# Sums of four scan steps at once, and experts' inputs gated on GpSimd instead of their outputs on VectorE

## The chip, the cores and the metric

One core of a Trainium2 chip runs the whole program, all 32 samples. The metric is the device time of one execution in microseconds (us), the median of three runs. The engines are TensorE (PE; its weight loads are PEld), VectorE (DVE), ScalarE (ACT), GpSimd (POOL) and SyncE (SP), which here issues all DMAs.

## The reference

The input is x, 32 samples of 128 channels by 64 by 22. It is cut here to what the change touches.

```python
# layer 0: x = x + LN(concat(fwd, bwd) @ fuse_w.T), on GroupNorm(x); each direction is a Mamba block:
def step(h, inp):                      # 22 positions of each of 64 rows, 256 channels, 16 states
    dt_l, B_l, C_l, u_l = inp
    dA = jnp.exp(dt_l[:, :, None] * A)
    h = dA * h + (dt_l * u_l)[:, :, None] * B_l[:, None, :]
    y = jnp.einsum('bds,bs->bd', h, C_l)
    return (h, y)
y = (y + xc * Dp) * jax.nn.silu(z)
# layer 1: t = t + attention(LN(t)), additive scores with tanh; then the experts:
router_probs = jax.nn.softmax(x @ router_w + router_b, axis=-1)       # 8 experts
top_p, top_i = jax.lax.top_k(router_probs, 2)
top_p = top_p / jnp.sum(top_p, axis=-1, keepdims=True)
expert_out = jnp.einsum('bnd,edc->bnec', x, expert_w) + expert_b
gathered = jnp.take_along_axis(expert_out, top_i[..., None], axis=2)
t = t + jnp.einsum('bnk,bnkc->bnc', top_p, gathered)
```

## The kernel before, in words

A sample is 1408 tokens, 11 tiles of 128, in blocks of 3, 4 and 4 (`BLOCKS`). `body` works on two samples; it is called once to prepare, once for the first pair, in a loop for the other fifteen pairs, and once for what is left. Each call ends with a barrier of all engines. Within a body the attention and the experts of one sample run while the scans of the next go on.

**The scans.** A sample has 6 units (3 chunks of 21 or 22 rows, 462 or 484 columns, by 2 directions), a unit has 16 steps (`NG`), and a step has 16 channels by 16 states on 128 partitions in two parts (`NSH`). Thus there are 3072 steps, and for each:

- SP loads two steps' rows of dt and of du, each repeated 8 times over the partitions, from the DRAM tensor `hand` into RR (`load`, L739), into one of two buffers;
- ACT makes the decay (`exp`, L869), POOL makes DBU = RR x BR (`dbu`, L819), into one of two buffers each;
- DVE runs two scans (`scan`, L1196) and one product with CR into the ring HC (`con`, L1206);
- PE sums over states with selection matrices (`add`, L1013), 4 matmuls with 32 output columns each for two steps, into one PSUM bank; the first of each half unit is preceded by a matmul with `diag` (L1007). `place` says which of the four column groups of PE a step uses; eight successive steps use groups 0, 1, 2, 3, 0, 1, 2, 3. When a half unit (8 steps) is summed, DVE gates it (`gate`, L1218).

HC has four buffers (`NHC`), and contraction K waits for the sum of the pair that held its buffer. For each unit there is also the convolution (`x1`, L1025 and L1026, two halves), the projections, dt (`dt1`, L1048), and two stores into `hand` (L709) and one into `hand_bc` (L716), from which BR and CR are loaded (L725).

**The experts** (`moe` m, one per block, 96 in all, 352 tiles). Gates LP come from DVE, rank on POOL, and are transposed on PE into PT (8 x tokens; `pt`, `ptc`). For each tile of 128 tokens PE multiplies the tokens X3T by the weights of four experts at a time (`ex`, L1137, 704 of them, token-major); DVE multiplies each result by its gates into PR (`exv`, L1334); PE adds T12, the eight gated results and the bias, by matmuls with the identity (`out`, L1149, L1151, L1152); ACT copies the result (L978), and SP stores a block (`so`, L747). PR is one buffer, and CMP and CMQ, the ranks' scratch, lie in it.

**What sets the order.** `plan` lists every piece of work with its engine, a duration in us, a due time in steps and what it follows; `arrange` plays it through, always giving a free engine the ready piece that is due first, and the resulting list per engine is what each engine executes, in that order, with semaphore waits. An entry of SP is followed by 2.0 us until its data count as there (`lag`). No engine passes over an instruction that waits. PSUM banks 5 to 7 are given out by the same plan.

## Time and profile before

| | |
|---|---|
| median of 3 runs | 14240.08 us (14231.45 to 14250.35) |
| profiled execution | 14341.0 us, its span 14339.3 us |
| granted TensorE clock, mean | 0.918 of 2.4 GHz |
| DVE busy | 12341.6 us |
| PE busy | 12027.7 us |
| ACT busy | 11469.6 us |
| POOL busy | 8912.1 us |
| DMA | 1947.72 MB, mean 136 GB/s |

Busy time is the union of an engine's instructions; the share of the span says how much room it has, and the idle time in front of a group of instructions, with who ended it, says what it lacked. A f32 matmul appears as two instructions of PE. Waits of SP's queue are for the DMAs that it issues in order.

### The profile page before, as it was taken

The page shows a single profiled execution, that of the slowest core. Times are in us where ns is not written, and L with a number is a line of the kernel's source. Part 1 is how long each engine was busy: PE and PEld are TensorE (multiplying, and loading weights), DVE is VectorE, ACT ScalarE, POOL GpSimd, SP SyncE. Part 2 cuts the span into 40 slices and gives each one's busy share as a digit, 9 for nine tenths or more (in the row PEclk, how much of TensorE's full clock was granted, in tenths as well). Part 3 has the DMA queues.
Part 4 walks back from the last instruction along what each step waited for, and adds up shares of the span by engine and source line. Part 5 has one row for each costly group of instructions (what it writes and reads, how often), then busy time and mean ns, then how long its engine had stood idle before and what let it go on. Part 6 is the DMA issues. An engine that isn't in the chain of part 4 may idle for free. (4 is left out here: it accounts for less than half of the span.)

```text
span 14339.3 us, 193682 instructions
## 1 busy us (share of the span) xinstructions
PE 12027.7 (84%) x60268; PEld 4906.6 (34%) x60268; DVE 12341.6 (86%) x16437; ACT 11469.6 (80%) x21393; POOL 8912.1 (62%) x5847
## 2 busy tenths in 40 slices
PE   5888888888888888888888888888888888888887
PEld 1333333333333333333333333333333333333333
DVE  6888888888988889888898898888888988888884
ACT  3877878788888778887788887788877878788786
POOL 5666666666666666666666666666666666666663
PEclk7999999999999999989999999999999999999998
DMA  4544444444444444444444444444444444444442
GB/s 131 142 132 139 137 138 141 135 140 136 141 138 136 137 136 142 140 138 137 135 139 137 136 139 136 139 138 138 140 131 139 137 138 143 134 139 136 139 139 63
DMA packets 1102839, 1947.72 MB, mean 136 GB/s; under 512 B 79156, under 2 KB 1080813, under 8 KB 1101679
## 3 DMA queue, kind: packets, MB, share of 16 engines
q1 hardware_dynamic: 1101678, 1933.98, 46.5%
q8 instruction: 517, 8.47, 0.3%
q14 instruction: 644, 5.27, 0.1%
HBM read 1713.50 MB, written 220.21 MB: 135 GB/s over the span
## 5 line engine op out<-in xcount | busy, mean ns | idle before, releaser
L819 POOL TENSOR_TENSOR DBU<-RR,BR 128x924 f32<-128x924 f32 (+1 forms) x3072 | 6704.2, 2187 | 4484.7 <-DVE ps L1196 2923.7
L1196 DVE TENSOR_TENSOR_SCAN ps<-ps,DBU 128x484 f32<-128x484 f32 (+1 forms) x6144 | 6735.4, 1127 | 985.5 <-POOL DBU L819 658.3
L927 ACT ACTIVATE THS<-GR,FC 128x512 f32<-128x512 f32 (+6 forms) x10752 | 5732.8, 597 | 424.8 <-PE ps L1061 371.6
L869 ACT ACTIVATE ps<-RR,aneg 128x484 f32<-128x484 f32 (+1 forms) x6144 | 3796.7, 642 | 1380.1 <-DVE HC L1206 778.9
L1061 PE MATMUL ps<-THS,w2b 128*32 128x512 f32 (+8 forms) x21504 | 2825.9, 531 | 885.7 <-ACT THS L927 650.9
L1206 DVE TENSOR_TENSOR HC<-ps,CR 128x924 f32<-128x924 f32 (+1 forms) x3072 | 3481.4, 1133 | 86.8
L1013 PE MATMUL ps<-HC,sel 128*32 128x484 f32 (+1 forms) x12288 | 3113.2, 630 | 264.6 <-DVE HC L1206 262.7
L1013 PEld LDWEIGHTS ps<-HC,sel 128*32 128x32 f32 x12288 | 718.2, 119 | 2271.9 <-issue 1615.0
L1025 PE MATMUL ps<-XP,w_conv 128*128 128x462 f32 (+1 forms) x3088 | 1369.6, 586 | 43.6 <-PEq L1367 31.1
L1061 PEld LDWEIGHTS ps<-THS,w2b 128*32 128x32 f32 x21504 | 604.1, 113 | 2170.0 <-ACT THS L927 1160.9
L1137 PE MATMUL ps<-ew,X3T 128*128 128x512 f32 x1408 | 808.1, 659 | 101.4 <-ACT PT L973 39.2
L1025 PEld LDWEIGHTS ps<-XP,w_conv 128*128 128x128 f32 x3088 | 572.6, 195 | 813.2 <-issue 748.9
L1151 PE MATMUL ps<-ident,PR 128*128 128x128 f32 x5632 | 687.9, 275 | 0.0
L886 ACT ACTIVATE TH<-ps 128x462 f32<-128x462 f32 (+1 forms) x772 | 421.3, 546 | 317.1 <-PE ps L1026 258.1
L1151 PEld LDWEIGHTS ps<-ident,PR 128*128 128x128 f32 x5632 | 658.7, 192 | 0.0
L1075 PE MATMUL ps<-XH,EX 128*128 128x129 f32 x4224 | 581.8, 288 | 67.3 <-POOL EX L844 40.1
L1075 PEld LDWEIGHTS ps<-XH,EX 128*128 128x128 f32 x4224 | 514.6, 196 | 256.4 <-issue 162.0
L935 ACT ACTIVATE EX<-ps,b2c 128x512 f32<-128x512 f32 (+3 forms) x672 | 391.0, 582 | 181.9 <-PE ps L1061 180.7
L1334 DVE TENSOR_TENSOR PR<-ps,LP 128x512 f32<-128x512 f32 x704 | 475.8, 678 | 67.2 <-PE ps L1137 52.7
L844 POOL TENSOR_TENSOR EX<-EX,above 128x128 f32<-128x128 f32 x352 | 161.4, 459 | 576.4 <-ACT EX L935 575.9
L1007 PE MATMUL ps<-XC,diag 128*128 128x462 f32 (+1 forms) x768 | 461.7, 687 | 60.7 <-DVE G L1218 60.5
L826 POOL TENSOR_TENSOR DT<-DT,SP 128x462 f32<-128x462 f32 (+1 forms) x386 | 448.9, 1186 | 38.8 <-ACT SP L916 38.5
(131 smaller groups left out, 10974.3 us busy)
## 6 DMA issues: line engine op xcount, KB each, us to landing
RR<-hand SPq DMA_DIRECT2D x4096, 231.0 KB
RR<-hand SPq DMA_DIRECT2D x2056, 242.0 KB
BR<-hand_bc SPq DMA_DIRECT2D x256, 231.0 KB
CR<-hand_bc SPq DMA_DIRECT2D x256, 231.0 KB
hand<-DT SPq DMA_DIRECT2D x128, 462.0 KB, 7.0
hand<-SP SPq DMA_DIRECT2D x128, 462.0 KB, 7.9
BR<-hand_bc SPq DMA_DIRECT2D x130, 242.0 KB
CR<-hand_bc SPq DMA_DIRECT2D x130, 242.0 KB
```

The source lines that it names most:

```text
L819: pool.tensor_tensor(DBU[:, K % 2, :, 0:w], RR[:, K // 2 % 2, 1, g % 2, 0:w].unsqueeze(1).broadcast_to([P, NSH, w]), BR[:, u % 2, :, 0:w], ...
L869: act.activation(ps[:, DA_BANK + K % 2 * NSH + j, 0:w], RR[:, K // 2 % 2, 0, g % 2, 0:w], ACT.Exp, scale=aneg[:, d, HALF * hb + 2 * t + pa ...
L927: act.activation(THS[:, t % RING, 0:width(p, q)], GR[:, start_of(p, q):edges(p)[1]], ACT.Tanh, bias=FC[:, 16 * kt + 4 * q + r:16 * kt + 4 ...
L1013: last = pe.matmul(ps[32 * t:32 * t + 32, Y_BANK, 0:w], sel[:, par, :], HC[:, (2 * b + i) % NHC, j, 0:w], start=False, stop=(2 * r + i) % ...
L1025: pe.matmul(o, w_conv[:, d, t, h * P:(h + 1) * P], taken(d, c, t), start=(t == 0), stop=False)
L1061: pe.matmul(ps[32 * q:32 * q + 32, S, at:at + L], w2b[:, r, :], THS[:, (t + q) % RING, 0:L], start=(r == 0), stop=(r == 3), skip_group_che ...
L1075: last = pe.matmul(ps[:, A, 0:P + 1], EX[:, at:at + P], XH[:, kt, :], start=(kt == 0), stop=(kt == it))
L1137: pe.matmul(ps[:, A, 0:4 * P], X3T[:, k * P:(k + 1) * P], ew[:, 4 * e:4 * e + 4, :].rearrange("p e n -> p (e n)"), start=True, stop=True). ...
L1151: pe.matmul(o, PR[:, e, :], ident[:, :], start=False, stop=False)
L1196: dve.tensor_tensor_scan(a, a, DBU[:, K % 2, j, 0:w], 0.0, ALU.mult, ALU.add).then_inc(scan_done, 1)
L1206: dve.tensor_tensor(HC[:, K % NHC, :, 0:w], ps[:, DA_BANK + K % 2 * NSH:DA_BANK + K % 2 * NSH + NSH, 0:w], CR[:, u % 2, :, 0:w], ALU.mult) ...
L1334: dve.tensor_tensor(PR[:, 4 * e:4 * e + 4, :], ps[:, bank_of[("ex", m, k, e)], 0:4 * P].rearrange("p (e n) -> p e n", e=4), LP[:, k, 4 * e ...
```

## The change

HC gets a fifth buffer and the sum takes four steps at once (`QUAD`): 8 matmuls with one wait, 768 times instead of 1536. Contraction K now waits for the sum that holds step K-5.

The experts are turned round. The gates PT are stored to a DRAM tensor (`gs`), and for each tile one DMA reads 8 rows of 128 gates back, repeated over all 128 partitions, into PR (`gl`, 512 KB). POOL multiplies PR in place by X3T, the tile's inputs, for all eight experts at once (`gx`). PE then multiplies each expert's weights by its gated inputs and adds them in PSUM (`out`). `ex` and `exv` are gone, and their PSUM banks with them.

To make room for the fifth buffer the single-row tiles `cb`, `ones` and `lnb` move to partition 64 of tiles that exist (`w_dt`, `CP`, and `lnb_`, which is new).

```diff
-    NHC = 4
+    NHC = 5
+    QUAD = 4
+    ROW1 = 64
...
+        cb, ones, lnb = w_dt[ROW1:ROW1 + 1, :, :], CP[ROW1:ROW1 + 1, :], lnb_[ROW1:ROW1 + 1, :]
+        hand_g = nc.dram_tensor("hand_g", [2, EXPERTS, PW], F32, kind="Internal").ap()
...
-                            K >= NHC and ("add", (K - NHC) // 2) or None)
+                            K >= NHC and ("add", (K - NHC) // QUAD) or None)
...
-                            add(("add", b), "pe", 1.6 + 0.95 * half, 2 * b + 1.8, ("con", 2 * b + 1),
+                            add(("add", b), "pe", 1.8 + 0.95 * half, QUAD * b + 3.8, ("con", QUAD * b + QUAD - 1),
...
+                    add(("gs", m), "sp", 1.0, at + 5.5, ("ptc", m))
...
+                        add(("gl", m, k), "sp", 2.5, at + 6 + 3.5 * k, ("gs", m), k and ("out", m, k - 1) or None, k and ("gl", m, k - 1) or None)
+                        add(("gx", m, k), "pool", 2.4, at + 7 + 3.5 * k, ("gl", m, k), ("x3c", m))
+                        add(("out", m, k), "pe", 2.8, at + 8 + 3.5 * k, ("gx", m, k), frees=("outc", m, k))
...
+                        if what == "gs":
+                            m = key[1]
+                            a, L = cols(moes[m])
+                            sp.wait_ge(pt_ev, m + 1)
+                            if m >= 2:
+                                sp.wait_ge(ld_g, 16 * moe_n[m - 1])
+                            sp.dma_start(hand_g[m % 2, :, 0:L], PT[:, 0:L]).then_inc(st_g, 16)
+                        if what == "gl":
+                            _, m, k = key
+                            sp.wait_ge(st_g, 16 * (m + 1))
+                            if moe_n[m] + k:
+                                sp.wait_ge(out_ps, moe_n[m] + k)
+                            sp.dma_start(PR[:, :, :], hand_g[m % 2, :, k * P:(k + 1) * P].unsqueeze(0).broadcast_to([P, EXPERTS, P])
+                                         ).then_inc(ld_g, 16)
...
+                        if what == "gx":
+                            _, m, k = key
+                            i = moe_n[m] + k
+                            pool.wait_ge(ld_g, 16 * (i + 1))
+                            pool.wait_ge(x3t_ev, m + 1)
+                            pool.tensor_tensor(PR[:, :, :], PR[:, :, :], X3T[:, k * P:(k + 1) * P].unsqueeze(1).broadcast_to([P, EXPERTS, P]),
+                                               ALU.mult).then_inc(gx_done, 1)
...
-                            pe.wait_ge(hc_done, 2 * b + 2)
+                            pe.wait_ge(hc_done, QUAD * (b + 1))
                             for j in range(NSH):
-                                for i in range(2):
-                                    h, t, par = place(2 * r + i)
+                                for i in range(QUAD):
+                                    h, t, par = place(QUAD * r + i)
                                     last = pe.matmul(ps[32 * t:32 * t + 32, Y_BANK, 0:w], sel[:, par, :],
...
-                        if what == "ex":
-                            _, m, k, e = key
-                            A = claim(key)
-                            pe.wait_ge(x3t_ev, m + 1)
-                            pe.matmul(ps[:, A, 0:4 * P], X3T[:, k * P:(k + 1) * P],
-                                      ew[:, 4 * e:4 * e + 4, :].rearrange("p e n -> p (e n)"), start=True,
-                                      stop=True).then_inc(ex_ps, 1)
...
-                            pe.wait_ge(ex_ev, 2 * (moe_n[m] + k + 1))
+                            pe.wait_ge(gx_done, moe_n[m] + k + 1)
...
                             for e in range(EXPERTS):
-                                pe.matmul(o, PR[:, e, :], ident[:, :], start=False, stop=False)
+                                pe.matmul(o, ew[:, e, :], PR[:, e, :], start=False, stop=False)
...
-                            dve.tensor_tensor(PR[:, 4 * e:4 * e + 4, :],
-                                              ps[:, bank_of[("ex", m, k, e)], 0:4 * P].rearrange("p (e n) -> p e n", e=4),
-                                              LP[:, k, 4 * e:4 * e + 4].unsqueeze(2).broadcast_to([P, 4, P]),
-                                              ALU.mult).then_inc(ex_ev, 1)
```

The plan gives every engine a new order. PE before, in the body of the loop, around one tile's experts (L1137 is `ex`, L1149 to L1152 `out`, L1013 a sum, L1061 scores):

```order
L1137 MATMUL ps<-ew,X3T 128x512 [waits x3t_ev,out_ev]
L1013 MATMUL ps<-HC,sel 32x462 [waits hc_done]
L1013 MATMUL ps<-HC,sel 32x462 x3
L1137 MATMUL ps<-ew,X3T 128x512 [waits x3t_ev,exp_done]
...
L1149 MATMUL ps<-ident,T 128x128 [waits pt_ev,t2_done,ex_ev]
L1151 MATMUL ps<-ident,PR 128x128 x8
L1152 MATMUL ps<-PT,eb 128x128
```

PE after, in the body of the loop at a tile's experts (L1164 are the expert matmuls, L1027 and L1033 the sum, L1095 the attention's weighted sums):

```order
L1027 MATMUL ps<-XC,diag 128x462 [waits xc_ready,g_done]
L1033 MATMUL ps<-HC,sel 32x462 [waits hc_done]
L1033 MATMUL ps<-HC,sel 32x462 x7
L1162 MATMUL ps<-ident,T 128x128 [waits pt_ev,t2_done,gx_done,cp_ready]
L1164 MATMUL ps<-PR,ew 128x128 x8
L1165 MATMUL ps<-PT,eb 128x128
```

The sum is eight matmuls behind one wait, and `out` has the wait for POOL's `gx_done` where two `ex` stood ahead of it. A body with scans has 48 sums in place of 96.

SP after, in the first body with scans, in a block of four tiles (L738 is a load of RR, L753 `gl`, L708 the stores of dt and du for the next unit):

```order
L753 DMA PR<-hand_g 128x8x128 [waits out_ps,st_g]
L738 DMA RR<-hand 128x1x484 [waits dbu_done]
L738 DMA RR<-hand 128x1x484
L738 DMA RR<-hand 128x1x484 [waits da_ready]
L738 DMA RR<-hand 128x1x484
...
L708 DMA hand<-DT 128x2x462 [waits dt_marked]
L708 DMA hand<-SP 128x2x462 [waits du_ready]
L738 DMA RR<-hand 128x1x462 [waits da_ready,st_dt]
L738 DMA RR<-hand 128x1x462
L753 DMA PR<-hand_g 128x8x128 [waits out_ps,st_g]
```

Before, no DMA of the experts stood there but the store of a whole block; now each tile has one that waits for the PE matmuls of the tile before it, with the loads of RR behind it.

POOL after, in the body of the loop, in a block of four tiles (L832 is `dbu`, L840 `gx`, L864 the mask):

```order
L832 TENSOR_TENSOR DBU<-RR,BR 128x2x462 [waits scan_done]
L840 TENSOR_TENSOR PR<-PR,X3T 128x1024 [waits x3t_ev,ld_g]
L832 TENSOR_TENSOR DBU<-RR,BR 128x2x462 [waits scan_done,ld_du0,ld_b0]
L832 TENSOR_TENSOR DBU<-RR,BR 128x2x462 [waits scan_done]
L832 TENSOR_TENSOR DBU<-RR,BR 128x2x462 [waits scan_done,ld_du1]
L864 TENSOR_TENSOR EX<-EX,above 128x128 [waits exp_done]
L832 TENSOR_TENSOR DBU<-RR,BR 128x2x462 [waits scan_done]
L840 TENSOR_TENSOR PR<-PR,X3T 128x1024 [waits x3t_ev,ld_g]
```

Where POOL had only DBUs and masks, a `gx` now stands after every few DBUs, and waits for its DMA in that place.

## Rows read from the trace of the kernel before

**Rows 1.** The page: busy time, share and instructions of each engine; the DMA queue's share.

```profile
PE 12027.7 (84%) x60268; PEld 4906.6 (34%) x60268; DVE 12341.6 (86%) x16437; ACT 11469.6 (80%) x21393; POOL 8912.1 (62%) x5847
...
q1 hardware_dynamic: 1101678, 1933.98, 46.5%
```

**Rows 2.** Groups by line of the whole span: busy us, mean ns, idle time before.

```profile
L1196 DVE TENSOR_TENSOR_SCAN ps<-ps,DBU 128x484 f32<-128x484 f32 (+1 forms) x6144 | 6735.4, 1127 | 985.5 <-POOL DBU L819 658.3 <-ACT ps L869 324.5
L819 POOL TENSOR_TENSOR DBU<-RR,BR 128x924 f32<-128x924 f32 (+1 forms) x3072 | 6704.2, 2187 | 4484.7 <-DVE ps L1196 2923.7 <-DMA RR<-hand 1169.3 <-issue 358.9
...
L1206 DVE TENSOR_TENSOR HC<-ps,CR 128x924 f32<-128x924 f32 (+1 forms) x3072 | 3481.4, 1133 | 86.8
...
L1137 PE MATMUL ps<-ew,X3T 128*128 128x512 f32 x1408 | 808.1, 659 | 101.4 <-ACT PT L973 39.2 <-DVE PR L1334 20.5 <-DVE XC L1227 11.3
...
L1334 DVE TENSOR_TENSOR PR<-ps,LP 128x512 f32<-128x512 f32 x704 | 475.8, 678 | 67.2 <-PE ps L1137 52.7 <-issue 10.6
```

**Rows 3.** Waits of DVE over the span: total us, times, longest.

```profile
DVE ps L1196 <- POOL DBU L819: 658.3, 220, 33.4
DVE ps L1196 <- ACT ps L869: 324.5, 260, 5.0
DVE rc L1250 <- PE ps L1075: 266.5, 103, 42.9
DVE T L1268 <- PE ps L1095: 174.5, 66, 9.2
DVE OB L1282 <- PE ps L1109: 80.4, 69, 3.6
...
DVE G L1218 <- PE ps L1013: 65.7, 59, 2.8
```

**Rows 4.** Timeline of PE: start us, us, operation, count, at three places.

```profile
4338.40 3.35 PE L1025 MATMUL ps<-XP,w_conv 128*128 128x462 f32 x8
...
4341.67 1.04 PE L1026 MATMUL ps<-ones,cb 1*128 1x462 f32 x2
...
6002.80 1.75 PE L1013 MATMUL ps<-HC,sel 128*32 128x462 f32 x8
...
14229.54 1.06 PE L1061 MATMUL ps<-THS,w2b 128*32 128x512 f32 x8
```

**Rows 5.** Waits of POOL, and of SP's DMA queue, over the span.

```profile
POOL DBU L819 <- DVE ps L1196: 2923.7, 1788, 5.8
...
POOL DBU L819 <- DMA RR<-hand: 1169.3, 286, 10.5
...
SPq L739 <- POOL DBU L819: 4216.3, 1045, 9.2
...
SPq L739 <- DMA hand<-DT: 754.0, 189, 9.3
SPq L725 <- DMA hand_bc<-CP: 725.5, 181, 7.6
```

**Rows 6.** Window in the set-up (last: DMA share, GB/s); `hand_bc` stores (L716) to landing.

```profile
9.00:11.50 2.50, 0.00 (x0) 0.00 (x0) 0.00 (x0) 0.00 (x0) 1.67 (x8) 1.00 0.86 249
...
DMA to landing us min/median/max: 1.6/5.8/8.1
```

**Rows 7.** Timeline of PE: one tile's experts at the very end.

```profile
14319.24 1.98 PE L1137 MATMUL ps<-ew,X3T 128*128 128x512 f32 x4
14322.11 0.46 PE L1149 MATMUL ps<-ident,T 128*128 128x128 f32 x2 [0.89 <-issue]
...
14324.29 0.48 PE L1152 MATMUL ps<-PT,eb 8*128 8x128 f32 x2
14324.70 1.98 PE L1137 MATMUL ps<-ew,X3T 128*128 128x512 f32 x4
```

**Rows 8.** Windows: us, busy and count of PE, PEld, DVE, ACT, POOL; PEclk, DMA share, GB/s.

```profile
6045.00:6049.00 4.00, 2.99 (x10) 0.87 (x8) 3.90 (x6) 4.00 (x9) 2.15 (x1) 1.00 0.52 153
14140.00:14290.00 150.00, 111.02 (x687) 49.46 (x688) 19.12 (x70) 119.78 (x238) 15.48 (x21) 0.80 0.03 9
```

68 lines of the change are left out of this document (26 added, 42 removed).

## The prediction

> **What bounds the kernel now.** I read the busy shares first. VectorE (DVE) is busy 12341.6 of 14339.3 us (86%), TensorE (PE) 84%, ScalarE 80%, GpSimd (POOL) 62% [rows 1]: no engine is idle for long, and DVE stands nearest to its span. What I take from the groups by line is DVE's load: 6144 scans and 3072 contractions are busy 6735.4 + 3481.4 = 10217 us [rows 2], so a step needs about 3.3 us of DVE, while 3072 steps in 14.3 ms run at 4.6 us each. The rest is DVE's other work and 1.99 ms of idle time. The waits of DVE say who ends that idle time: 658.3 us DBU from POOL, 324.5 us the exponentials from ScalarE, and in the four rows on PE together 587 us (266.5 + 174.5 + 80.4 + 65.7) [rows 3]. So the scan chain on DVE is the bound, and it is stopped in small pieces by all its suppliers. An edit gains what it takes off DVE, plus a share of the waits; it loses what it puts in front of a DBU, an exponential or a load of RR.
>
> **The experts' evictions leave DVE.** The 704 products of gate and expert output take 475.8 us, and DVE stood idle 67.2 us before them [rows 2]. Both go, because nothing on DVE takes their place: **-543 us**.
>
> **PE.** The 704 expert matmuls go, 808.1 us [rows 2]. The eight matmuls of `out` stay eight of the same size, with the operands exchanged: 0. A sum over two steps is 4 matmuls (8 rows of the profile, since an f32 matmul is two) in 1.75 us; four scores, which lie on four different column groups, take 1.06 us at 512 columns [rows 4]. Four steps of one quad lie on four column groups too, so 8 matmuls should take about 2 x 1.06 x 462/512 = 1.9 us where two sums took 3.5: 768 x 1.6 = 1.2 ms less work. Together about 2.0 ms, 17% of PE's busy time. PE is not the bound, so this only shortens waits behind its queue: of the 587 us [rows 3] the bounds are 0 and all of it. The largest of them, `rc`, has one wait of 42.9 us, a chain and not a queue; so I take a fifth, near PE's own reduction: **-120 us**.
>
> **The new ring of HC.** The contraction of step 4b+5 waits for the sum of steps 4b to 4b+3. Between the end of contraction 4b+3 and that of 4b+5 there are two pairs of scans and one contraction, 2.13 + 1.12 + 2.13 = 5.4 us at the barest pace; before, a ring of four with pairs left one step more, and DVE was idle only 86.8 us before contractions [rows 2]. A quad of 1.9 us fits, but behind one half of the convolution (3.35 + 1.04 us [rows 4]) it comes 0.9 us late. Bounds: 0, and 768 x 0.9 = 690 us if it always stood so; PE's order mostly places the sum first, so near the lower end: **+50 us**.
>
> **The new work of POOL.** `gx` multiplies 128 x 1024 values; by DBU's 924 to 968 values in 2187 ns [rows 2] it takes 2.4 us, 352 times: 853 us on POOL, whose share goes from 62 to 68%. What may hide it is POOL's wait for the scan, 2923.7 us in 1788 waits, 1.6 us each [rows 5]; even at DVE's bare pace of 3.3 us a step, one `gx` between two DBUs costs nothing: a DBU may start when the scan two steps back ends and is needed 4.4 us later (contraction, two scans, contraction), takes 2.2 and has 2.2 to spare, and a `gx` ahead makes it 2.4 + 2.2 - 3.3 = 1.3 us late. Bounds: 0 and 853 us. I take 0 and leave the rest to a rival, because in the new order of POOL one or more DBUs stand between any two `gx`, except in the last body.
> The same product costs 1133 ns on DVE for 924 values and 2187 ns on POOL, 1.9 times as much [rows 2]. The Trainium skill's GPSIMD Engine Reference (Engine selection) advises VectorE for an elementwise product of two tiles, POOL being about twice as slow; the trace agrees. Added up by that rule alone the change would lose, 853 us put in for 476 taken out; but the rows say DVE has 14% idle and POOL 38%.
>
> **The new DMAs.** SP issues 96 stores of gates (`gs`), 352 loads (`gl`) of 512 KB in 512-byte pieces, and they stand among the loads of RR in SP's one queue. A load's transfer is bounded by the set-up phase, where such a tile and others moved at 249 GB/s and 0.86 of all engines [rows 6]: 512 KB takes 2.1 us. With issue and landing I estimate 3.5 to 4.5 us in all; the store is like that of `hand_bc`, 5.8 us to landing [rows 6]. `gl` waits for that landing and for the `out` before it, and while SP waits, no load of RR is issued. The rows show what such standing costs: SP waited 725.5 us in 181 waits for `hand_bc` and 754.0 us in 189 for `hand` [rows 5], and the exponentials, which need the loads behind, made DVE wait 324.5 us [rows 3]. That is 324.5/370 = 0.88 us of DVE for each such wait. For 96 + 352 new waits: **+390 us**. Bounds: 0, and 448 x 4.0 us (the whole wait) = 1.8 ms.
>
> **Edges.** At the very end nothing covers the experts. A tile there takes 5.46 us (14319.24 to 14324.70) [rows 7]; after, 3.5 + 2.4 + 2.7 = 8.6. Four tiles and the store of gates, 5.8: **+18 us**. The ones and bias rows on partition 64 have the same columns as before: 0. So have the sixteen body ends, each with a barrier: 0, since `gx` of the last block stands ahead of the last DBUs.
>
> **Sum.** 14341 - 543 - 120 + 50 + 390 + 18 = 14136 us for the profiled execution. The median of the runs is 0.993 of that execution (14240.08/14341.0), so 14037, said as **14035 us**, 1.4% less.
>
> **Rivals.**
> (B) **PE was the master.** Half the 587 us of waits go, the ring and `gl` never hold anything, only the 96 stores cost their 0.88: 14341 - 543 - 294 + 84 + 18 = 13606, times 0.993: **13510**. For it: PE at 84% and so many of DVE's rows that end in PE. Against: every engine's order is written out, so a faster PE mostly waits for its next supplier.
> (C) **POOL stands at `gx` with the DBUs behind it: slower.** Here `gl` lands later than the order supposes: the plan counts 4.5 us, a landing like `hand_bc`'s is 5.8 [rows 6], so POOL waits 1.3 us, then works 2.4, and has 1.6 of cover: 2.1 us each, 732 us. Sum 14341 - 543 - 120 + 732 + 84 + 50 + 18 = 14562, times 0.993: **14460**. It decides from 1.5 us a `gx` on (543 + 120 - 84 - 50 - 18 = 511 us over 352). For it: POOL already waits 1169.3 us for loads of RR in 286 waits [rows 5], and DVE's largest wait is for POOL. Against: two thirds of POOL's waits are for the scan, not for data.
> (D) **The loads take it back: no change.** While only RR is loaded, the DMA share stands at 0.52 and not near 1 [rows 8], as if half the engines carried it. The mean of 46.5% [rows 1] would then be 93% of that half, and `gl`, which loads all, adds 352 x 0.86 x 2.1 us = 636 us to it, one for one. 14341 - 543 - 120 + 636 + 18 = 14332, times 0.993: **14231**. Against: SP waited 4216.3 us for POOL to free RR [rows 5], so loads are asked for late and not served late. The Trainium skill's DMA: Bandwidth & Descriptors (Rules for kernel authors) says that a leading broadcast of c copies confines a DMA to c engines and that 128 partitions outermost use all sixteen; RR has eight copies in front and `gl` 128. The share of 0.52 agrees.
> The clock is no rival of its own: with PE 74% busy the granted clock was 0.80 of 2.4 GHz [rows 8], over the whole execution, at 84%, 0.918; PE at 70% of the span and 0.80 would need 12028 - 2000 = 10000 us x 0.918/0.80 = 11500 us, still less than now.
>
> **Chances.** Forecast 0.45, (B) 0.15, (C) 0.28, (D) 0.12. The range 13500 to 14480 leaves out what lies below half of (B) and beyond (C)'s time. A measurement of this kernel can tell 0.2% (28 us) from no change. Faster: most of the forecast, all of (B), some of (D): 0.64. Same: 0.1. Slower: (C) and a little of the forecast: 0.26.
>
> **What would show it.** DVE busy near 11866 us, PE near 10000, POOL near 9770. Right: DVE's waits for PE shorter, those for ScalarE larger by some 400 us with SP standing at the gates' loads; the sums' 16 rows of a quad in about 1.9 us. (B): no wait grows. (C): DBU or `gx` ended by DMA PR, and DVE's wait for POOL grown by over 500 us. (D): waits for DMA RR grown on POOL and ScalarE alike, with the share above 0.55. The ring would show as idle time before the contraction, ended by PE. Wrong in any case: DVE busy unchanged, or a quad that takes 3.5 us.

## The result, and the profile after

The changed kernel takes **14545.15 us** (median of 4 runs, 14506.32 to 14572.75) where the kernel before took 14242.12 in the same session (14231.45 to 14250.35): ratio **1.0207**, 95% interval 1.0183 to 1.0231. It is slower by 2.1%; the forecast was 1.4% faster, and its range ended at 14480. The profiled execution is the slowest of the four: span 14571.0 us, 14572.75 with what lies around it, granted clock 0.825 in place of 0.918.

The page of the changed kernel: busy us, share and instructions of each engine, then the DMA queue.

```profile
PE 10994.1 (75%) x58860; PEld 4892.0 (34%) x58860; DVE 12056.1 (83%) x15733; ACT 11484.5 (79%) x21393; POOL 9715.3 (67%) x6198
...
q1 hardware_dynamic: 1469294, 2120.00, 50.1%
```

Against [rows 1] DVE lost 285.5 us of work, not 475.8, and its idle time in the span grew from 1998 to 2515 us: 517 - 285 = 232, the growth of the span. By rows the idle time grew before the scans (+287), the gate (+148), the contraction (+78), XC (+75) and T (+39), and shrank before `rc` (-89) and OB (-41), and by the 67 us that had stood before the evictions. PE lost 1033.6 us of work.

Its groups by line (busy us, mean ns | idle before, and what ended it):

```profile
L832 POOL TENSOR_TENSOR DBU<-RR,BR 128x924 f32<-128x924 f32 (+1 forms) x3072 | 6685.2, 2183 | 3265.2 <-DVE ps L1209 1869.9
L1209 DVE TENSOR_TENSOR_SCAN ps<-ps,DBU 128x484 f32<-128x484 f32 (+1 forms) x6144 | 6710.6, 1127 | 1272.6 <-POOL DBU L832 759.5
...
L1219 DVE TENSOR_TENSOR HC<-ps,CR 128x924 f32<-128x924 f32 (+1 forms) x3072 | 3479.5, 1134 | 164.6 <-PE ps L1033 79.6
L1033 PE MATMUL ps<-HC,sel 128*32 128x484 f32 (+1 forms) x12288 | 1666.4, 662 | 306.4 <-DVE HC L1219 306.4
...
L840 POOL TENSOR_TENSOR PR<-PR,X3T 128x1024 f32<-128x1024 f32 x352 | 829.8, 2358 | 709.8 <-DMA PR<-hand_g 707.2
```

The scan, the DBU and the contraction take what they took [rows 2]. The scans' idle time is up from 985.5 to 1272.6 us, the contraction's from 86.8 to 164.6. `gx` takes its 2.4 us, but POOL stands another 709.8 us before it.

Waits of DVE (us in total, times, longest):

```profile
DVE ps L1209 <- POOL DBU L832: 759.5, 373, 32.4
DVE ps L1209 <- ACT ps L889: 506.9, 321, 10.7
DVE T L1281 <- PE ps L1115: 213.3, 68, 9.2
DVE G L1231 <- PE ps L1033: 213.1, 95, 6.7
DVE rc L1263 <- PE ps L1095: 179.5, 71, 72.3
...
DVE HC L1219 <- PE ps L1033: 79.6, 50, 3.1
...
DVE OB L1295 <- PE ps L1129: 38.6, 28, 3.6
```

Beside [rows 3]: the scans' wait for POOL +101, for ScalarE +182, the gate's wait for the sum (G) +147, and 80 us of waits of the contraction for the ring that were not there.

Waits of the others in the changed kernel (us in total, times, longest); POOL's:

```profile
POOL DBU L832 <- DVE ps L1209: 1869.9, 1258, 6.3
POOL DBU L832 <- DMA RR<-hand: 1166.4, 351, 10.1
POOL PR L840 <- DMA PR<-hand_g: 707.2, 254, 10.7
```

PE's, before `out`:

```profile
PE ps L1162 <- issue: 532.1, 144, 8.2
```

SP's, in its DMA queue:

```profile
SPq L738 <- POOL DBU L832: 3136.9, 941, 10.8
...
SPq L752 <- PE ps L1165: 499.6, 187, 12.4
...
SPq L747 <- ACT PT L993: 334.1, 63, 59.1
...
SPq L753 <- DMA hand_g<-PT: 199.7, 48, 6.5
```

POOL waits 1054 us less for the scan than in [rows 5] (2923.7 before); in its place stand 803 us more of work and 707 us of waiting for gates' loads, 254 times, 2.8 us each. SP stands at the gates' DMAs 298 times, 1033 us in all: L752 is a load that waits for the `out` before it, L747 the store, L753 the load that waits for the store. The first row of PE's `out` stands 532.1 us; the view names no releaser there, but it is `gx` that it waits for, as the next view shows. Section 6 of the page has the load's landing, in us from issue:

```profile
PR<-hand_g SPq DMA_DIRECT2D x352, 512.0 KB, 6.7
```

**One place where it goes wrong.** The timeline from 9826 to 9849 us: start, us, engine, line, operation, count, [idle before]. SP's rows:

```profile
9827.22 0.30 SPq L747 DMA_DIRECT2D hand_g<-PT  x1
9833.49 0.38 SPq L753 DMA_DIRECT2D PR<-hand_g  x1
9833.91 11.85 SPq L738 DMA_DIRECT2D RR<-hand  x8
```

POOL's:

```profile
9833.27 2.20 POOL L832 TENSOR_TENSOR DBU<-RR,BR 128x924 f32<-128x924 f32 x1 [1.52 <-DVE ps L1209]
9840.11 2.35 POOL L840 TENSOR_TENSOR PR<-PR,X3T 128x1024 f32<-128x1024 f32 x1 [4.65 <-DMA PR<-hand_g]
9842.42 4.24 POOL L832 TENSOR_TENSOR DBU<-RR,BR 128x924 f32<-128x924 f32 x2
```

PE's:

```profile
9833.65 1.76 PE L1033 MATMUL ps<-HC,sel 128*32 128x462 f32 x16
9835.23 1.04 PE L1081 MATMUL ps<-THS,w2b 128*32 128x512 f32 x8
9842.56 0.77 PE L1162 MATMUL ps<-ident,T 128*128 128x128 f32 x2 [6.29 <-issue]
```

DVE's:

```profile
9839.56 1.12 DVE L1219 TENSOR_TENSOR HC<-ps,CR 128x924 f32<-128x924 f32 x1
9844.59 2.14 DVE L1209 TENSOR_TENSOR_SCAN ps<-ps,DBU 128x462 f32<-128x462 f32 x2 [3.92 <-POOL DBU L832]
```

SP issues the gates' store at 9827.22 and their load 6.3 us later, when the store has landed. The load lands 6.6 us after its issue, at 9840.1. POOL, next in its order, has stood 4.65 us for it; then `gx`, then the DBU, and the scan has stood 3.92 us. PE stood 6.29 us at `out` from the moment that it had nothing else ahead of it, since `out` takes its turn in PE's order too. How much of the scans' idle time is of this kind? By the records of the instructions, 563 of the 1157 us that stand before the first scan of a DBU stand where that DBU comes first or second behind a `gx`. Before the change all first scans together had 942.

PE's first row also shows a step that held: the 16 rows of a quad took 1.76 us (9833.65). Over the whole span PE's sums take 1666.4 us where they took 3113.2.

### The profile page after: what moved, and what is told of

It is laid out like the page before. It is cut to its first block and busy times, and to the rows that moved or that the text cites. A ratio compares the mean times of both kernels' runs of the same rounds, so it can differ in the third digit from the quotient of the medians.

```text
span 14571.0 us, 190286 instructions
## 1 busy us (share of the span) xinstructions
PE 10994.1 (75%) x58860; PEld 4892.0 (34%) x58860; DVE 12056.1 (83%) x15733; ACT 11484.5 (79%) x21393; POOL 9715.3 (67%) x6198
## 3 DMA queue, kind: packets, MB, share of 16 engines
q1 hardware_dynamic: 1469294, 2120.00, 50.1%
## 5 line engine op out<-in xcount | busy, mean ns | idle before, releaser
L832 POOL TENSOR_TENSOR DBU<-RR,BR 128x924 f32<-128x924 f32 (+1 forms) x3072 | 6685.2, 2183 | 3265.2 <-DVE ps L1209 1869.9
L1209 DVE TENSOR_TENSOR_SCAN ps<-ps,DBU 128x484 f32<-128x484 f32 (+1 forms) x6144 | 6710.6, 1127 | 1272.6 <-POOL DBU L832 759.5
L1081 PE MATMUL ps<-THS,w2b 128*32 128x512 f32 (+8 forms) x21504 | 2715.0, 579 | 1391.1 <-ACT THS L947 1280.2
L1219 DVE TENSOR_TENSOR HC<-ps,CR 128x924 f32<-128x924 f32 (+1 forms) x3072 | 3479.5, 1134 | 164.6 <-PE ps L1033 79.6
L1033 PE MATMUL ps<-HC,sel 128*32 128x484 f32 (+1 forms) x12288 | 1666.4, 662 | 306.4 <-DVE HC L1219 306.4
L1045 PE MATMUL ps<-XP,w_conv 128*128 128x462 f32 (+1 forms) x3088 | 1513.1, 637 | 153.5 <-ACT EX L955 93.8
L840 POOL TENSOR_TENSOR PR<-PR,X3T 128x1024 f32<-128x1024 f32 x352 | 829.8, 2358 | 709.8 <-DMA PR<-hand_g 707.2
L1033 PEld LDWEIGHTS ps<-HC,sel 128*32 128x32 f32 x12288 | 431.3, 124 | 1419.8 <-issue 899.4
L1164 PE MATMUL ps<-PR,ew 128*128 128x128 f32 x5632 | 890.0, 326 | 0.0
L1164 PEld LDWEIGHTS ps<-PR,ew 128*128 128x128 f32 x5632 | 863.9, 242 | 0.0
L1095 PE MATMUL ps<-XH,EX 128*128 128x129 f32 x4224 | 682.2, 322 | 104.9 <-POOL EX L864 85.8
L1095 PEld LDWEIGHTS ps<-XH,EX 128*128 128x128 f32 x4224 | 619.5, 229 | 288.9 <-issue 190.4
L1162 PE MATMUL ps<-ident,T 128*128 128x128 f32 x704 | 202.3, 376 | 601.7 <-issue 532.1
L1052 PE MATMUL ps<-XP,w_z 128*128 128x462 f32 (+1 forms) x772 | 483.5, 725 | 92.9 <-ACT OB L963 31.6
L1027 PE MATMUL ps<-XC,diag 128*128 128x462 f32 (+1 forms) x768 | 548.5, 806 | 4.8 <-DVE G L1231 4.8
```

The source lines that it names most:

```text
L832: pool.tensor_tensor(DBU[:, K % 2, :, 0:w], RR[:, K // 2 % 2, 1, g % 2, 0:w].unsqueeze(1).broadcast_to([P, NSH, w]), BR[:, u % 2, :, 0:w], ...
L840: pool.tensor_tensor(PR[:, :, :], PR[:, :, :], X3T[:, k * P:(k + 1) * P].unsqueeze(1).broadcast_to([P, EXPERTS, P]), ALU.mult).then_inc(gx ...
L1027: pe.matmul(ps[:, Y_BANK, 0:w], diag[:, d, h, :], XC[:, u % 2, h, 0:w], start=True, stop=False, skip_group_check=True)
L1033: last = pe.matmul(ps[32 * t:32 * t + 32, Y_BANK, 0:w], sel[:, par, :], HC[:, (QUAD * b + i) % NHC, j, 0:w], start=False, stop=(QUAD * r + ...
L1045: pe.matmul(o, w_conv[:, d, t, h * P:(h + 1) * P], taken(d, c, t), start=(t == 0), stop=False)
L1081: pe.matmul(ps[32 * q:32 * q + 32, S, at:at + L], w2b[:, r, :], THS[:, (t + q) % RING, 0:L], start=(r == 0), stop=(r == 3), skip_group_che ...
```

## The experiments

Ratios are to the kernel before, measured on the same chip in the same session, with 95% intervals.

One thing matters for every number below. The plan is made anew for each kernel. An edit of the halves, of the number of buffers or of a duration in the plan gives all engines another order of work; cutting the load in size or in pieces leaves the order as it is. The last two runs change the order and nothing else, and are worth 2.7 and 1.4%. So an order by itself can be worth as much as anything below, and what the other edits that bring a new order gave is theirs and the order's together.

### The two halves of the change, each alone

**q4_only**: the changed kernel with the experts of before (TensorE products, DVE evictions). Sums over four steps and the constant rows on partition 64 stay.

> Only the sums of four steps with the ring of five (and the single rows on partition 64); the experts are as before. Theory E (the experts' new DMAs and waits cost the time): this alone is not slower, 0.985 to 1.0 of before, since PE loses 1.2 ms of work. Theory Q (a sum of four comes too late for the gate and the ring): slower, 1.01 to 1.02, with DVE's waits for the sums (G and HC) at some 290 us as in the changed kernel. Theory C (the clock): granted clock already near 0.85 and 1.005 to 1.02.

Measured: **1.0035** (1.0020 to 1.0049), clock 0.865, DVE busy 12301.5, PE busy 11285.7 (12027.7 before). That is above E's range and below those of Q and C; G's and HC's waits for the sum are 125 us together, not 290. The idle time that grew most is the one before the evictions, from 67.2 to 226.1 us; 168.0 of it is ended by PE's expert products.

**experts_only**: the change with sums over two steps and four buffers, so the experts' new way alone.

```diff
-    NHC = 5
-    QUAD = 4
+    NHC = 4
+    QUAD = 2
```

> Only the gated inputs; sums over two steps and a ring of four as before. Theory E: 1.015 to 1.03, with GpSimd waiting some 700 us for the gates' DMA and the exponentials' wait near 500 us. Theory Q: 0.98 to 1.0, the 476 us off VectorE come through. Theory C: clock near 0.90 and about 1.005.

Measured: **0.9994** (0.9983 to 1.0005), clock 0.896. The time is in Q's range and not in E's, but E's sign is there too: POOL waits 708.7 us for the gates' DMA. DVE's work fell by 363 us and its idle time rose by 314. **after_again**, the unchanged changed kernel in a later session:

> The changed kernel once more, beside the kernel before on the same chip as the three that follow. If the halves add up (theory S: 1.0035 x 0.9994) it is near 1.003; if they multiply each other's waits (theory M) it is 1.015 to 1.023 again.

Measured: 1.0208 (1.0187 to 1.0230). So 1.0035 x 0.9994 = 1.003 for the halves and 1.021 for the whole: apart they cost 0.3%, together 1.8% more. Neither half earns what the forecast gave it, and a further loss appears only where both are present. None of the three theories had this.

### Is it the clock?

**after_filled** keeps PE busy with matmuls of zeros where it would stand before a sum.

```diff
+                            for _ in range(FILL):
+                                pe.matmul(ps[0:32, Y_BANK, 0:P], zero[:, 0:32], zero[:, :], start=False, stop=False,
+                                          skip_group_check=True)
```

> The changed kernel with 24 small bf16 matmuls of zeros (128 columns) added to each sum before its wait, 768 x 24; they add zero to the sum. Theory C: granted clock back to 0.9 or more and the time 0.5 to 2% below the changed kernel, although PE has more to do. Theories E and Q: PE's queue is longer, time the same or up to 2% above the changed kernel.

Measured: **1.0305** (1.0258 to 1.0351), clock 0.858 in place of 0.825. G's wait for the sum rose from 213.1 to 396.1 us and the contraction's from 79.6 to 210.6. The fillers stand in the same queue as the sums, and the queue cost more than the clock gave. The clock rose to 0.858 and not to 0.9, so this tells nothing for a higher clock by itself; it shows that DVE is sensitive to how late a sum comes. What the low clock does not do is force the loss: two_bufs_wide below has 0.838 and runs at 0.9886.

### The ring of HC

**ring_six** has six buffers of C*H in place of five (the gates and the bias of the experts moved to partitions 96 to 103 to make room).

```diff
-    NHC = 5
+    NHC = 6
```

> The changed kernel with six buffers in HC, so that the contraction of step 4b+6 and not 4b+5 waits for the sum; PT and the bias move to partitions 96 to 103 of tiles that exist, to make room. Theory R (the tight ring is what the two halves share): 1.0 to 1.01 of before, the contraction's waits for the sum (80 us) gone and the sums no later for the gate. If the sum's own lateness for the gate is the price: gate waits stay near 200 us and the time within 0.5% of the changed kernel.

Measured: **1.0121** (1.0104 to 1.0139): 0.9% of the 2.1 come back, a little less than theory R wanted. **q4_ring_six** is the same with the experts of before:

> The sum over four steps with the old experts and six buffers of C*H in place of five. In q4_only (1.0035) the contraction's waits for the sum were 43.7 us and in ring_six 0. If the short ring is what the quad loses by, this gains what ring_six gained over the change (0.9%): 0.995 or less. If the ring costs only when GpSimd's side is late too, little: 1.000 to 1.004.

Measured: **0.9966** (0.9954 to 0.9978), against 1.0035 with five. Waits of DVE in q4_only, with five buffers:

```profile
DVE ps L1198 <- POOL DBU L821: 428.3, 166, 33.6
DVE ps L1198 <- ACT ps L871: 347.3, 332, 6.9
```

and in q4_ring_six:

```profile
DVE ps L1199 <- POOL DBU L822: 440.8, 159, 31.9
...
DVE ps L1199 <- ACT ps L872: 203.7, 184, 3.4
```

With the old experts the sixth buffer takes away the contraction's own wait (43.7 us), but also 144 us of the scans' waits for ScalarE; in ring_six it is the contraction's 80 us, 75 of the gate's and 94 of the scans' waits for POOL, against 130 us more before `rc` and 91 more before OB. Going from five buffers to six, with the new order that comes with it, gave 0.7 and 0.9%, the larger part of it in waits that I had not connected with the ring. By the records, the time from the end of a sum to the contraction that needs its buffer has a median of 7.5 us and a 5% point of 3.0 before, and 3.3 and 0.15 in the changed kernel: what was a margin is none. q4_only has nearly the same two, 3.4 and 0.3, so the quad alone takes the margin away.

### A second buffer, and a load of an eighth

**experts_two_bufs** and **after_two_bufs** give the gates two buffers, so that a load may be under way while the previous tile is used. The load waits for the `out` two tiles back and is due a tile earlier in the plan.

```diff
-        PR = sb("PR", [P, EXPERTS, P])
+        PR = sb("PR", [P, 2, EXPERTS, P])
...
-                        add(("gl", m, k), "sp", 2.5, at + 6 + 3.5 * k, ("gs", m), k and ("out", m, k - 1) or None, k and ("gl", m, k - 1) or None)
+                        add(("gl", m, k), "sp", 2.5, at + 6 + 3.5 * max(k - 1, 0), ("gs", m), k > 1 and ("out", m, k - 2) or None, k and ("gl", m, k - 1) or None)
```

> As experts_only, with two buffers of PR, so that a tile's gates are loaded while the tile before is multiplied; 4 KB more. Theory E in the form 'GpSimd stands waiting for the gates' landing': GpSimd's wait for that DMA falls from some 700 to under 250 us and the time by 1 to 2.5% against experts_only. If the DMA traffic itself or GpSimd's own work were the price, less than 0.5% comes back.

Measured: **0.9975** (0.9961 to 0.9989), 0.2% under experts_only. This speaks against theory E in its form: POOL's wait for the gates fell only from 708.7 to 503.5 us, and the scans' wait for POOL did not fall (734.5 and 854.0).

> The changed kernel with two buffers of PR. Theory G (GpSimd standing for the gates holds the DBUs and PE behind it, and in the changed kernel that stopped the sums too): GpSimd's wait for the DMA below 500 us and 0.5 to 1.5% below the changed kernel. With theory R alone: within 0.3% of it.

Measured: **1.0009** (0.9993 to 1.0026). It is 2.0% under the change, more than theory G wanted, with POOL's wait for the gates still at 501.0 us; PE's wait at `out` fell from 532.1 to 184.0 and G's for the sum from 213.1 to 94.3. With two buffers the quad costs 1.0009/0.9975 = 1.003, what it costs alone. (after_two_bufs also has the gates at partitions 96 to 103 and two order rules more in the planner, so that it is not one edit.)

**after_small_load** loads one row of gates in place of eight, 64 KB. It leaves out the other seven experts' gates: POOL multiplies whatever PR holds.

```diff
-                            sp.dma_start(PR[:, :, :], hand_g[m % 2, :, k * P:(k + 1) * P].unsqueeze(0).broadcast_to([P, EXPERTS, P])
+                            sp.dma_start(PR[:, 0:1, :], hand_g[m % 2, 0:1, k * P:(k + 1) * P].unsqueeze(0).broadcast_to([P, 1, P])
```

> The changed kernel, but each of the 352 loads of gates carries one expert's row only, 64 KB in place of 512; GpSimd multiplies old contents for the other seven, so that the experts' sum is left out in part, and PR is filled once in the set-up. Theory T (the traffic and the landing time of the loads are the price): GpSimd's wait for that DMA below 450 us, and 0.7 to 1.5% below the changed kernel. If it is the place in SP's order and GpSimd's own 2.4 us: within 0.4%.

Measured: **0.9894** (0.9867 to 0.9920), 3.1% under the change, twice what was expected at most, with the order of the work unchanged. POOL's wait for the gates fell from 707.2 to 232.5 us, the scans' wait for POOL from 759.5 to 452.2, PE's at `out` from 532.1 to 292.0. Everything that the change loses, and more, hangs on what these 352 loads carry.

### Waiting, bytes or pieces

**traffic_alone** is after_small_load with the other 448 KB loaded into a tile that no engine reads.

> after_small_load (64 KB a load, 0.989) plus a second load of the other 448 KB into a scratch tile that no engine reads: the traffic of the changed kernel without anybody's waiting for it. Leaves out the same part of the experts' sum as after_small_load. If the late landing at GpSimd is what the 3.1% between the two are, this stays at 0.99 to 1.00; if it is the traffic itself (the row repeats and the scan's inputs landing later behind it), it goes back to 1.015 or more. Between: the two share it, in the proportion that it shows. DBU's waits for the row repeats and the scan's waits for POOL tell which.

Measured: **1.0113** (1.0097 to 1.0128; the gates lie at partitions 96 to 103 here). Of the 3.1%, 2.2 come back with the traffic alone and 0.9 with the waiting for all of it. The two are not cleanly apart, as traffic makes others wait: POOL's wait for the 64 KB rose again from 232.5 to 313.1 us, its wait for RR from 1157.0 to 1380.6, and PE's at `out` from 292.0 to 396.4. Then the same bytes in 128 pieces, not 896, **traffic_4k_pieces**:

> traffic_alone with the scratch load in 128 pieces of 3.5 KB: the same bytes that nobody waits for, an eighth of the pieces. Leaves out the same part of the experts' sum as traffic_alone. after_small_load was 0.989, traffic_alone 1.011. P: back to 0.990 to 0.996. If the 448 KB themselves are the price: 1.005 to 1.011.

Measured: **1.0030** (1.0013 to 1.0047): 0.8% are the pieces, 1.4% the bytes. It lies between what the two theories gave. But for the added loads the order of the work is the same in all three. **two_bufs_wide** and **after_4k_pieces** lay the gates tile by tile in DRAM:

```diff
-        hand_g = nc.dram_tensor("hand_g", [2, EXPERTS, PW], F32, kind="Internal").ap()
+        hand_g = nc.dram_tensor("hand_g", [2, MAXT, EXPERTS, P], F32, kind="Internal").ap()
...
-                            sp.dma_start(PR[:, :, :], hand_g[m % 2, :, k * P:(k + 1) * P].unsqueeze(0).broadcast_to([P, EXPERTS, P])
+                            sp.dma_start(PR[:, :, :].rearrange("p e n -> p (e n)"), hand_g[m % 2, k].rearrange("e n -> (e n)").unsqueeze(0).broadcast_to([P, EXPERTS * P])
```

> after_two_bufs with the gates laid out tile by tile in DRAM, so that each partition's load is one piece of 4 KB in place of eight of 512 B; same 512 KB, same order of work but for that. If the landing of the gates' loads (8.7 us in after_two_bufs) and the queue that they fill are set by the number of pieces, the landing falls to 5 us or less, the group 'gx waits for its load' falls under 300 us and the time falls to 0.985 to 0.995 of before. If the bytes set it (512 KB at some 270 GB/s is 1.9 us of all engines), the share of the DMA and the landing stay, and so does the time: 1.000, within 0.003.

Measured: **0.9886** (0.9868 to 0.9904), 1.2% under after_two_bufs with the same order. The time is where theory P wanted it, but two of its signs are not: the landing is 7.8 us at the median (8.7 before the edit), not 5, and POOL's wait for its load 359.0 us, not under 300.

> The changed kernel with one edit: the gates lie tile by tile in DRAM, so each partition's load is one piece of 4 KB (128 pieces) and not eight of 512 B (1024 pieces). One buffer, five buffers of C*H, nothing else. Theory P (pieces): in the changed kernel the SP instruction of a row repeat that follows a gates' load takes up to 3.2 us in place of 0.567 (236 us in all over that, 67 in after_small_load, 52 in two_bufs_wide), so the row repeats are late; then this falls to 0.995 to 1.008 of before and the excess of the row repeats' instructions to under 80 us. Theory W (GpSimd's wait for the one buffer is what is left): it stays at 1.012 to 1.018, since one buffer's load still lands only after the contraction before it.

Measured: **1.0106** (1.0089 to 1.0123), 1.0% under the change. Its landing is still 6.2 us at the median (6.7 before the edit), and POOL and PE go on standing. That lies between the two theories: the pieces are half of the loss. A second buffer on top, with its new order, takes another 2.2% (0.9886). One place where the pieces cost is SP's queue, in the changed kernel from 1967 us on (start, us, line, count):

```profile
1967.69 1.18 SPq L738 DMA_DIRECT2D RR<-hand  x2
1968.97 1.18 SPq L724 DMA_DIRECT2D CR<-hand_bc  x2
1970.25 0.40 SPq L753 DMA_DIRECT2D PR<-hand_g  x1
1972.48 3.09 SPq L738 DMA_DIRECT2D RR<-hand  x2
```

Two issues of RR take 1.18 us ahead of the gates' load of 1024 pieces, and 3.09 behind it. Summed over 6152 issues of RR, the time beyond 0.567 us each is 47 us before, 236 in the changed kernel, 67 in after_small_load and 64 in after_4k_pieces. This excess is no measure of the time, though: after_two_bufs has 369 us of it, the most of all, and is 2.0% faster than the change. The pieces also cost in the DMA engines: from the packets' records, the 512-byte ones take 882 us of all sixteen engines, the same bytes in 4 KB pieces 692 in after_4k_pieces and 648 in two_bufs_wide.

**experts_wide**, **experts_4k_pieces** and **ring_4k_pieces** put the pieces beside the other edits:

> The experts alone, sums over two steps, two buffers of gates, the load in 4 KB pieces. experts_two_bufs was 0.9975. If pieces matter, 0.985 to 0.993, faster than before by a clear margin; if bytes alone matter, 0.9975 again.

Measured: **0.9876** (0.9857 to 0.9895), within the range for pieces.

> experts_only (0.9994) with the load in 4 KB pieces, one buffer, sums over two steps. It completes the square with q4_only (1.0035), experts_only and after_4k_pieces: P says that the 1.7% by which the two halves cost more together than apart comes from the pieces, so that with this kernel near 0.990 after_4k_pieces lies at 0.990 x 1.0035 = 0.993, within 0.4%. If the halves still cost over 1% more together, the interaction is of another cause.

Measured: **0.9885** (0.9868 to 0.9901), near the 0.990 that P supposed; but after_4k_pieces lies at 1.0106 and not at 0.993.

> ring_six (1.0121) with the load in 4 KB pieces, one buffer. P and the ring together: the two gains add, so it lies 0.6 to 0.9% under after_4k_pieces, near 0.990. If the ring only cost what the late row repeats cost, it equals after_4k_pieces within 0.3%.

Measured: **1.0103** (1.0084 to 1.0122), the same as with five buffers: the sixth buffer gave 0.9% with small pieces and nothing with large ones, so in the changed kernel those two gains overlap. With the old experts, which have no such loads, it gave 0.7% all the same, and a new order alone may do that too. And the square does not close: 1.0106/0.9885 = 1.022. My theory that the pieces make the interaction of the halves falls.

| one core, ratio to before | two steps a sum | four steps a sum | quotient |
|---|---|---|---|
| experts of before | 1 | 1.0035 | 1.0035 |
| new experts, one buffer | 0.9994 | 1.0208 | 1.021 |
| ... 4 KB pieces | 0.9885 | 1.0106 | 1.022 |
| ... two buffers | 0.9975 | 1.0009 | 1.003 |
| ... two buffers, 4 KB pieces | 0.9876 | 0.9886 | 1.001 |
| ... one buffer, load planned at 4.7 | 0.9857 | 0.9942 | 1.009 |

### One number of the plan

The planner counts a gates' load as 2.5 (and the store as 1.0 before the first of them), so it puts `gx` and `out` where the data would be if a load landed 4.5 us after its start (2.5 and the 2.0 of `lag`). With 4.7 that is 6.7 us, the median landing in the changed kernel.

```diff
-                        add(("gl", m, k), "sp", 2.5, at + 6 + 3.5 * k, ("gs", m), k and ("out", m, k - 1) or None, k and ("gl", m, k - 1) or None)
+                        add(("gl", m, k), "sp", 4.7, at + 6 + 3.5 * k, ("gs", m), k and ("out", m, k - 1) or None, k and ("gl", m, k - 1) or None)
```

> The changed kernel with one number of the planner's table: the gates' load is counted as 4.7 in place of 2.5. Same instructions and traffic, other places: TensorE's out of a tile stands behind more other matmuls. The pieces did not explain the 2% by which the halves cost more together (after_4k_pieces over experts_4k_pieces 1.022, q4_only 1.0035), and with two buffers of gates it is gone (1.001). Theory S: with one buffer TensorE stands at out (532 us in the changed kernel, 312 in experts_only, 93 in two_bufs_wide) with the sum over four steps behind it, which has 3.3 us to spare in place of 7.8. Then out's wait falls under 300 us, the waits of the gate and of the contraction for the sum fall from 213 and 80 us to q4_only's 82 and 44, and the time to 1.000 to 1.010 of before. If the place does not matter: 1.018 to 1.023. If the plan gets worse elsewhere (it moves the convolution and the scores too), it is above 1.02 with the waits for ScalarE grown.

Measured: **0.9942** (0.9925 to 0.9958): 2.7% of the time for one number, with every instruction and byte the same and another order on every engine. That is more than any of the three ranges gave. PE's wait at `out` is 152.8 us in place of 532.1, POOL's at `gx` 477.4 in place of 707.2. Waits of DVE in this kernel:

```profile
DVE ps L1209 <- POOL DBU L832: 499.6, 250, 33.1
DVE ps L1209 <- ACT ps L889: 367.6, 238, 7.6
DVE rc L1263 <- PE ps L1095: 286.8, 102, 74.5
DVE G L1231 <- PE ps L1033: 204.1, 111, 6.1
...
DVE T L1281 <- PE ps L1115: 96.7, 53, 6.5
```

> The same number of the table in experts_only (sums over two steps, 0.9994). S: the sum has 7.8 us to spare here, so TensorE's wait at out falls as well but the time moves by less than half of what after_plan_cost moves by: 0.993 to 1.000. If both kernels move by the same amount, the plan's number acts by something else than the sum behind out, and the interaction stays open.

Measured: **0.9857** (0.9835 to 0.9879), the fastest kernel of the study. Here the number gives 1.4%, a little over half of the 2.7, where theory S wanted less than half; and in after_plan_cost the contraction's wait for the sum fell to 43.7 us as S wanted, but G's stayed at 204.1 us where S wanted 82. So the sum behind `out` is not what mainly carries it. What is shown: the interaction of the halves goes from 1.8% (1.021 over q4_only's 1.0035) to 0.5% when the load is planned nearer to its landing, and to nothing with a second buffer and the order that comes with it. What carries it stays open: of the 413 us by which the idle time before first scans falls (1157 to 744), 197 lie behind a `gx` (first or second DBU) and 216 elsewhere, and this edit moves the convolution, the scores and the loads of RR too, so that a part may be a luckier order that has nothing to do with the load. POOL's wait for the gates is not the measure: it is 480.3 us in after_4k_pieces and 477.4 here, and the times are 1.6% apart. PE's wait at `out` is nearer to one: 449.1 us there, 152.8 here, 184.0 in after_two_bufs and 93.3 in two_bufs_wide.

## Why the prediction was wrong

Its sum was 14136 for an execution that took 14572.75, 437 us too low. By DVE's account 190 of them are work (12056.1 busy where 11866 was forecast) and 246 idle time (2515 where its terms leave 2269). By parts: the quad (-120 + 50) was to give 0.995 alone and gave 1.0035; the experts (-543 + 390 + 18) 0.991 and gave 0.9994; and 1.8% stands on neither. The step that failed is the one on the gates' load: a landing of 3.5 to 4.5 us, and nothing charged to POOL and PE for waiting for it. Two more terms were mis-sized, the evictions and PE's.

- **Evictions leave DVE, -543.** The mechanism held, the size did not: DVE's work fell by 285.5 us and the 67.2 us of idle time went, 353 in all. So 190 us of the 437 are here. Two things lie between. Summed one by one the DVE instructions fell by 364 us and not by 285.5, since the evictions partly overlapped their neighbours. And small DVE operations that nobody had touched took 115 us more (last section).
- **PE, -120.** The quad is as forecast: its 16 rows take 1.76 or 1.84 us at the median, by width (1.9 forecast), and the sums gave back 1447 us (1.2 ms forecast). But PE's total fell by 1034 and not 2.0 ms: the granted clock went from 0.918 to 0.825, and 21504 scores went from 531 to 579 ns on average. With its operands exchanged, `out` was to cost nothing more; its eight products went from 687.9 to 890.0 us. The prediction had said that this cannot make PE the bound, which is so, and had then counted the shorter queue in full. The four rows of DVE's waits for PE went from 587 to 645 us, where 467 stood. What counts for DVE is when its piece comes and not how busy PE is: G's wait for the sum was 66 us before, 82 in q4_only, 149 in experts_only, 213 with both, and 94 with both and two buffers; in these it goes with PE's wait at `out`, but in after_plan_cost it stays at 204 where that wait is 153, so this is not all of it.
- **The ring, +50.** The waits of its own are 80 us, near the forecast. But a sixth buffer gave 0.9% (124 us) here, 0.7% with the old experts, and with 4 KB pieces nothing. What the short ring costs beyond its own waits differs from kernel to kernel, and the sixth buffer brings a new order too, so it stays open; the bound of 690 us was never near.
- **`gx` on POOL, 0, and the landing of 3.5 to 4.5 us.** This is the step that failed. The product itself is free or nearly so (after_small_load still does all 352 of them and runs at 0.989). The landing is 6.7 us at the median, and 4.9 to 5.6 in the quiet tail, where nothing else is on the queue: even there it is above the estimate. The sum charged the load with what SP's standing costs others and nothing for the engines that wait for the data: POOL stands 707.2 us at `gx` and PE 532.1 at `out`. Small load, second buffer and one number of the plan give back 3.1, 2.0 and 2.7%, and each shortens both waits. At an unchanged order only the first is shown, and 2.2 of its 3.1 came back when the bytes were loaded for nobody; the other two have new orders besides.
- **SP's waits, +390.** SP stood at the gates' DMAs 298 times where 448 were charged, and its waits for `hand` and `hand_bc` fell from 1480 to 988 us. The scans' waits for ScalarE, the forecast's sign, grew by 182 us. Right in kind, and too high. But 0.8 to 1.0% of the time sits in something that I had as free, the number of pieces of a load.
- **Edges, +18.** A last tile takes 12.1 to 13.1 us, not 8.6; the changed kernel's tail:

```profile
14549.40 0.77 PE L1162 MATMUL ps<-ident,T 128*128 128x128 f32 x2 [7.93 <-issue]
14549.97 3.62 PE L1164 MATMUL ps<-PR,ew 128*128 128x128 f32 x16
...
14562.48 0.76 PE L1162 MATMUL ps<-ident,T 128*128 128x128 f32 x2 [8.21 <-issue]
```

Four times some 4 us more than forecast, about 15 us of the 437.

Of the rivals, **(C)** named what happened: POOL at `gx` with the DBUs behind, because the load lands later than the plan supposes. It put 1.3 us of waiting on each of 352; the trace has 2.8 us on 254. By its own sign it was half right: POOL's wait for the load is there, 707.2 us, but DVE's wait for POOL grew by 101 us and not by over 500, while the idle time before the gate grew by 148, before the contraction by 78, and the scans' wait for the exponentials by 182. It also lacked that PE stands at the same load. That its time of 14460 lies nearest to the measured 14545 is partly luck, since its 732 us were to stand where 101 came. **(D)** was not so far off either: the bytes alone are 1.4%, but its signs are absent: the share of the DMA went only from 46.5% to 50.1%, POOL's waits for RR did not grow (1169.3 and 1166.4) and ScalarE's fell (462.5 and 310.9). The Trainium skill's DMA: Bandwidth & Descriptors (Rules for kernel authors) advises to issue a DMA early and wait for it late; the second buffer does that, and gave 2.0% in the changed kernel and 0.2% in experts_only. **(B)** is out: PE was freed of 1034 us of work and DVE's waits for it grew.

## What to carry to other kernels

When work moves to an engine that waits for a DMA, price the wait and all queues that stand behind it (here POOL, PE, and ScalarE, which stood 516.8 us for the results of `out`), with a landing time from a loaded stretch, and put that same time into whatever plans the order: one stale number, with the order that followed from it, was worth more (2.7%) than any part of the change. A load that repeats rows should be laid out so that each partition's part is one long piece; it gave 1.0 to 1.2% in four pairs of kernels and 0.2% in a fifth. Two halves of a change must be measured together, since their costs need not add (0.3% apart, 2.1% together), and a sum that is done for more steps at once takes its slack from whatever ring feeds it. And where a planner orders all the work, an edit of one part is an edit of the whole order; the pairs that keep the order say most.

## What was not expected of the hardware

**A DVE operation can stand behind a burst of POOL, and the profile books it as busy.** The timeline of experts_plan_cost at 8570 us (start, us, engine, line, operation, count), DVE's row:

```profile
8571.53 7.56 DVE L1366 TENSOR_SCALAR XP<-XL,gm,gsm 128x1408 f32<-128x1408 f32 x1
```

and POOL's:

```profile
8569.59 4.27 POOL L832 TENSOR_TENSOR DBU<-RR,BR 128x924 f32<-128x924 f32 x2
8573.82 2.30 POOL L846 TENSOR_TENSOR DT<-DT,SP 128x462 f32<-128x462 f32 x2
8576.07 2.27 POOL L853 TENSOR_TENSOR SP<-DT,XC 128x462 f32<-128x462 f32 x2
```

The same operation takes 1.01 us where POOL is idle (at 46.82 us of that execution) and 7.56 here, where it starts within a DBU and ends 0.75 us after POOL's last product. It makes 33 x 5.3 = 175 us of DVE "work" in that kernel, some 140 more than 33 x 1.0, and still that kernel is the fastest. In 28 of the 33 it ends 0.75 us after the end of a POOL instruction. Groups by line of DVE (busy us, mean ns | idle before) in the kernel before:

```profile
L1287 DVE TENSOR_SCALAR FC<-FC,b1c 128x64 f32<-128x64 f32 (+1 forms) x96 | 66.6, 694 | 3.4
L1364 DVE TENSOR_SCALAR XP<-XL,gm,gsm 128x1408 f32<-128x1408 f32 x33 | 64.4, 1951 | 0.7 <-POOL gsm L854 0.7
```

and in the changed one:

```profile
L1300 DVE TENSOR_SCALAR FC<-FC,b1c 128x64 f32<-128x64 f32 (+1 forms) x96 | 121.3, 1263 | 3.4
L1366 DVE TENSOR_SCALAR XP<-XL,gm,gsm 128x1408 f32<-128x1408 f32 x33 | 78.3, 2373 | 1.1 <-POOL gsm L874 0.7 <-issue 0.4
```

FC takes a quarter of a microsecond when nothing holds it (249 ns at least, 255 at the median before), so the rest of its mean of 694 and 1263 ns is taken for waiting. With LP (189 to 504 ns, 96 times), XP and the two small group-norm operations this makes the 115 us. How much there is of it goes with the order of the work and not with `gx` alone: q4_only has no `gx`, and there LP takes 656 ns, FC 539 and XP 1006. These operations read and write SBUF only; the scans and contractions, which also use PSUM, kept their mean durations (1127 and 1127 ns, 1133 and 1134). The Trainium skill's SBUF — State Buffer (Who interferes with whom) says that DVE in some forms and GpSimd take one port pair for a whole instruction and the other blocks; the trace agrees, and shows more: DVE was held through six POOL instructions on end, the first of them under way.

**Issuing a DMA of many pieces holds the next ones.** RR's issues behind a load of 1024 pieces took up to 3.2 us in place of 0.567; in after_4k_pieces, behind loads of 128 pieces, at most 1.6. Before the change the longest was 1.5.
